# Expert rows added by the scatter into one DRAM row per token

## The diff under test

There is one row of ytab per token. It is preset to x by a second store of each block pair, and the scatters add to it. Each scatter waits until the one in front has landed, since a token's two rows can come from neighbouring tiles. Padding entries now name 128 spare rows behind the table (a row each within a tile), where they were out of bounds before. The zeroing of ytab, the loads of x and of row pairs and the adds of the pairs go. The input x (feats) is loaded during the loop, where xtab was; F and feats change places in the memory.

```diff
-    ytab = nc.dram_tensor("ytab", (2 * N + P, D), F32, kind="Internal").ap()
+    ytab = nc.dram_tensor("ytab", (NPAD + P, D), F32, kind="Internal").ap()
...
-            sp.dma_start(ytab[0:n * P, :].rearrange("(p r) d -> p r d", p=P),
-                         zeros[:, :].unsqueeze(1).to_broadcast([P, n, D])).then_inc(y_zeroed, 16)
-            sp.dma_start(ytab[n * P:2 * N, :], zeros[0:2 * N - n * P, :]).then_inc(y_zeroed, 16)
+            sp.dma_start(ytab[NPAD:NPAD + P, :], zeros[:, :]).then_inc(pads_zeroed, 16)
...
             def store_x(j, s, nb):
                 sp.wait_ge(x_made, j * 2 + (nb + 2))
-                sp.dma_start(xtab[ds(j * (2 * P), nb * P), :].rearrange("(b p) d -> p b d", p=P), pair_x[s][:, 0:nb, :]).then_inc(x_out[s], 16)
+                for a in (xtab, ytab):
+                    sp.dma_start(a[ds(j * (2 * P), nb * P), :].rearrange("(b p) d -> p b d", p=P), pair_x[s][:, 0:nb, :]).then_inc(x_out[s], 16)
...
-                            sp.dma_start(F[:, j * BLK7:(j + 1) * BLK7, :], blocks(xtab, j * BLK7, BLK7)).then_inc(x_in, 16)
+                            n = BLK7 if j < NPC - 1 else BLK7 - 1
+                            sp.dma_start(feats[:, j * BLK7:j * BLK7 + n, :], blocks(x, j * BLK7, n)).then_inc(f_in, 16)
...
-                sp.dma_start(results[g][0:q].rearrange("p b k d -> p b (k d)"), group_of(pairs, g)).then_inc(y_in[g], 16)
-            for g in range(NFG + 1):
-                q, b = group(g)
-                if g < NFG:
-                    sp.wait_ge(y_summed, g // 2 + 1)
-                sp.dma_start(feats[0:q, b], group_of(x, g)).then_inc(f_in[g // 3], 16)
+                sp.dma_start(F[0:q, b], group_of(ytab, g)).then_inc(y_in[g], 16)
...
+                            landed = pool.to_reg(i * 16 + (32 if s > 0 else 16))
+                            pool.wait_ge(tiles_ready, 1)
+                            pool.wait_ge(y_out[(s - 1) % RING], landed)
                             pool.indirect_dma_start(ytab, bass.IndirectOffsetOnAxis(ap=lt[:, s, 1:2], axis=0), yo[:, s, :], None,
-                                                    bounds_check=2 * N - 1, oob_is_err=False
-                                                    ).then_inc(y_out[s], 16)
+                                                    compute_op=ALU.add).then_inc(y_out[s], 16)
...
+            pool.wait_ge(f_in, 16 * (NPC + 1))
             for g in range(NFG + 1):
                 q, b = group(g)
                 v = feats[0:q, b]
-                pool.wait_ge(f_in[g // 3], 16 * len(range(g // 3 * 3, min(g // 3 * 3 + 3, NFG + 1))))
                 pool.tensor_tensor(v, v, gb_s[0:q, 1, :].unsqueeze(1).to_broadcast(list(v.shape)), ALU.add).then_inc(f_ready, 1)
...
+            dve.tensor_scalar(padlist[:, :, 1], padlist[:, :, 1], P - 1, NPAD, ALU.bitwise_and, ALU.bitwise_or)
...
-                dve.tensor_tensor(F[0:q, b], F[0:q, b], results[g][0:q, :, 0], ALU.add)
-                dve.drain()
-                dve.tensor_tensor(F[0:q, b], F[0:q, b], results[g][0:q, :, 1], ALU.add).then_inc(y_summed, 1)
```

More of the change, by code:

```diff
@@ L107, in gnn_kernel @@
         G = big[:, :].rearrange("p (b d) -> p b d", b=NB)
-        F = big[:, 0:NB * D].rearrange("p (b d) -> p b d", b=NB)
+        feats = big[:, 0:NB * D].rearrange("p (b d) -> p b d", b=NB)
         FB = NB * D
@@ L179, in gnn_kernel @@
         b1_s = work[0:NEXP, T5:T5 + H]
[L182 to L187, removed]
+        F = part(0, NB * D).rearrange("p (b d) -> p b d", b=NB)
+        assert T5 + H <= AW + OHW and T5 >= AW and NB * D <= AW + OHW and FB + RING * (HK + 1) * D <= NB * 2 * D
         NWIN = NWT * P
@@ L301, in gnn_kernel @@
         src_in, feats_first, feats_in, weights_in, bases_in, pads_out = sem("src_in"), sem("feats_first"), sem("feats_in"), sem("weights_in"), sem("bases_in"), sem("pads_out")
-        tails_set, lists_set, lists_out, y_zeroed = sem("tails_set"), sem("lists_set"), sem("lists_out"), sem("y_zeroed")
+        tails_set, pads_numbered, lists_set, lists_out, pads_zeroed = sem("tails_set"), sem("pads_numbered"), sem("lists_set"), sem("lists_out"), sem("pads_zeroed")
         iotas, consts, b1_in = sem("iotas"), sem("consts"), sem("b1_in")
@@ L332, in gnn_kernel @@
         x_out = [sem("x_out0"), sem("x_out1")]
-        x_in = sem("x_in")
+        f_in = sem("f_in")
         tables, tables_col, tiles_ready, b1_turned, b1_ready = (
@@ L342, in gnn_kernel @@
             sem("tx_done"), sem("tx_ready"), sem("h_done"), sem("hs_ready"), sem("hT_done"), sem("h1_ready"), sem("tile_done"), sem("y_ready"))
-        y_in, f_in = [sem(f"y_in{g}") for g in range(NFG + 1)], [sem(f"f_in{m}") for m in range(-(-(NFG + 1) // 3))]
-        y_summed, sum_done = sem("y_summed"), sem("sum_done")
+        y_in = [sem(f"y_in{g}") for g in range(NFG + 1)]
+        sum_done = sem("sum_done")
         centred, squared, sq_halved, sq_done = sem("centred"), sem("squared"), sem("sq_halved"), sem("sq_done")
@@ L353, in x_out_total @@
         def x_out_total(parity):
-            return 16 * sum(j % 2 == parity for j in range(NPAIR + 1))
+            return 32 * sum(j % 2 == parity for j in range(NPAIR + 1))
         def res_out_total(m):
@@ L427, in _ @@
             sp.wait_ge(consts, 1)
-            n = N * 2 // P
-            sp.dma_start(ytab[0:n * P, :].rearrange("(p r) d -> p r d", p=P),
-                         zeros[:, :].unsqueeze(1).to_broadcast([P, n, D])).then_inc(y_zeroed, 16)
-            sp.dma_start(ytab[n * P:2 * N, :], zeros[0:2 * N - n * P, :]).then_inc(y_zeroed, 16)
+            sp.dma_start(ytab[NPAD:NPAD + P, :], zeros[:, :]).then_inc(pads_zeroed, 16)
             sp.wait_ge(general_ready, 1)
@@ L503, in _ @@
                         for j in pieces:
-                            sp.dma_start(F[:, j * BLK7:(j + 1) * BLK7, :], blocks(xtab, j * BLK7, BLK7)).then_inc(x_in, 16)
+                            n = BLK7 if j < NPC - 1 else BLK7 - 1
+                            sp.dma_start(feats[:, j * BLK7:j * BLK7 + n, :], blocks(x, j * BLK7, n)).then_inc(f_in, 16)
+                            if n < BLK7:
+                                sp.dma_start(feats[0:TAIL, NB - 1, :], x[(NB - 1) * P:N, :]).then_inc(f_in, 16)
             n_tiles = sp.snap(last)
@@ L511, in _ @@
                 sp.wait_ge(y_out[s], sent)
-            pairs = ytab[0:2 * N, :].rearrange("(n k) d -> n (k d)", k=2)
             for g in range(NFG + 1):
                 q, b = group(g)
-                sp.dma_start(results[g][0:q].rearrange("p b k d -> p b (k d)"), group_of(pairs, g)).then_inc(y_in[g], 16)
-            for g in range(NFG + 1):
-                q, b = group(g)
-                if g < NFG:
-                    sp.wait_ge(y_summed, g // 2 + 1)
-                sp.dma_start(feats[0:q, b], group_of(x, g)).then_inc(f_in[g // 3], 16)
+                sp.dma_start(F[0:q, b], group_of(ytab, g)).then_inc(y_in[g], 16)
             for g in range(NFG + 1):
@@ L534, in _ @@
             pool.memset(padlist[:, :, 0], N)
-            pool.memset(padlist[:, :, 1], 2 * N)
-            pool.memset(padlist[:, :, 2:4], 0).then_inc(lists_set, 1)
+            pool.memset(padlist[:, :, 2:4], 0)
+            pool.iota(padlist[:, :, 1], [[1, NSLOT // P]], base=0, channel_multiplier=NSLOT // P).then_inc(pads_numbered, 1)
             pool.iota(tok_i[:, :, :, 0], [[P, NB], [0, 2]], base=0, channel_multiplier=1)
-            pool.iota(tok_i[:, :, :, 1], [[2 * P, NB], [1, 2]], base=0, channel_multiplier=2).then_inc(iotas, 1)
+            pool.iota(tok_i[:, :, :, 1], [[P, NB], [0, 2]], base=0, channel_multiplier=1).then_inc(iotas, 1)
             def add_bias(j):
@@ L573, in _ @@
                                                 ).then_inc(slow_rows_in, 16)
-            pool.wait_ge(y_zeroed, 32)
+            pool.wait_ge(pads_zeroed, 16)
             for s in range(RING):
-                pool.dma_start(ytab[2 * N + s:2 * N + s + 1, :], zeros[0:1, :]).then_inc(y_out[s], 16)
+                pool.dma_start(ytab[NPAD + s:NPAD + s + 1, :], zeros[0:1, :]).then_inc(y_out[s], 16)
             def send(j, s, nb, valid):
@@ L1159, in _, with over_nodes @@
                     tiles_from(i, 1, None)
-            def over_nodes(ps, ready, a, done, halves=1):
+            def over_nodes(ps, a, done, halves=1):
                 for g in range(NFG + 1):
                     q, b = group(g)
-                    pe.wait_ge(ready, g + 1)
+                    if halves == 1:
+                        pe.wait_ge(y_in[g], 16)
+                    else:
+                        pe.wait_ge(sq_halved, g + 1)
                     for i in range(b.start, b.stop if g == NFG else b.start + BPG // halves):
@@ L1168, in over_nodes @@
                 m.then_inc(done, 1)
-            over_nodes(sum_ps, y_summed, F, sum_done)
-            over_nodes(sq_ps, sq_halved, squares, sq_done, 2)
+            over_nodes(sum_ps, F, sum_done)
+            over_nodes(sq_ps, squares, sq_done, 2)
         @block.vector
@@ L1200, in _ @@
```

(10 more changed lines are left out.)

## The computation

```python
x = gc + (feats @ W_res + b_res)
# _moe_ff(x, ...): top 2 of 64 experts, gates g_s, rows sorted by expert
h1 = gelu(einsum('ecd,edh->ech', h, w1) + b1[:, None, :])
h2 = einsum('ech,ehd->ecd', h1, w2) + b2[:, None, :]
core = zeros((N, D)).at[tok_s].add(g_s[:, None] * y_s)
y = x + core
mean = jnp.mean(y, axis=0)
var = jnp.mean((y - mean) ** 2, axis=0)
r = (y - mean) * rsqrt(var + BN_EPS) * gamma + beta
out = layernorm(feats + r)
```

## Where the time went without the edit

| | us |
|---|---|
| median of 3 runs (1825.3 to 1828.55) | 1827.36 |
| the profiled execution | 1825.11 |
| its span | 1823.3 |

### Its profile

The page is one execution under the profiler, slowest core; times in us unless marked ns, Lnnn a source line. Parts: engine busy times, 40 slices in busy tenths (PEclk is TensorE's granted clock), DMA queues, the critical chain, the costliest instruction groups (busy, mean ns, idle before and its releaser), DMA issues.

```text
span 1823.3 us, 41142 instructions
## 1 busy us (share of the span) xinstructions
PE 1529.3 (84%) x10540; PEld 1161.1 (64%) x10541; DVE 1141.4 (63%) x2354; ACT 956.6 (52%) x1546; POOL 563.5 (31%) x462
## 2 busy tenths in 40 slices
PE   4797566999999999999999984999999999995410
PEld 3676455777777777777777772666666666663310
DVE  6797988677677776777767752333333333335986
ACT  1347448777777777777777751333333333330115
POOL 1657400112112121121211213344444444440671
PEclk9898877999999999999999996999999999998765
DMA  8201344000000000000000005776676567557504
GB/s 252 87 26 43 104 166 148 25 13 12 23 12 23 12 12 23 12 23 12 12 23 12 21 9 161 236 243 212 192 234 208 162 211 239 168 179 266 163 0 141
DMA packets 163469, 187.70 MB, mean 103 GB/s; under 512 B 33364, under 2 KB 131703, under 8 KB 163266
## 3 DMA queue, kind: packets, MB, share of 16 engines
q1 hardware_dynamic: 143666, 149.93, 25.6%
q0 software_dynamic: 18144, 35.99, 6.3%
q10 hardware_dynamic: 1616, 1.28, 0.3%
HBM read 140.89 MB, written 51.34 MB: 105 GB/s over the span
## 4 chain that ended last, share of the span: by engine, by line
PE 66%; DVE 8%; issue 7%; ACT 7%; POOL 3%; SPq 3%; DMA 3%; DVEq 1%; ACTq 0%; POOLq 0%
PE banks L999 27%; PE banks L1107 11%; PE banks L1124 11%; PE banks L987 8%; ACT counts_r L751 4%; PE banks L1116 3%; POOL work L552 2%; POOL work L557 2%; PE banks L1091 2%; DVE big L1603 1%; DVE work L1214 1%; PE banks L1018 1%; DVE big L1634 1%; ACT work L647 1%; DMA big<-ytab 1%
## 5 line engine op out<-in xcount | busy, mean ns | idle before, releaser
L751 ACT CAST counts_r<-banks 128x784 fp32r<-128x784 f32 x392 | 584.5, 1597 | 199.7 <-PE banks L987 194.8
L999 PE MATMUL banks<-parts_r,counts_r 128*128 128x512 f32 x2401 | 617.5, 403 | 25.3 <-ACT counts_r L751 21.4
L999 PEld LDWEIGHTS banks<-parts_r,counts_r 128*128 128x128 f32 x2401 | 435.2, 189 | 128.8 <-issue 45.4
L1214 DVE TENSOR_TENSOR work<-edge,iota_two 128x1024 bf16<-128x1024 bf16 (+1 forms) x784 | 436.4, 623 | 85.0 <-PE banks L987 75.3
L586 POOL DMA_INDIRECT lists<-entry,slot x98 | 116.7, 1191 | 687.6 <-DVEq L1455 637.5
L1124 PEld LDWEIGHTS banks<-big,work 128*128 128x128 f32 x992 | 187.1, 190 | 81.5 <-issue 58.0
L1107 PE MATMUL banks<-work 128*128 x496 | 237.5, 602 | 0.5 <-issue 0.4
L1124 PE MATMUL banks<-big,work 128*128 x992 | 234.8, 379 | 1.1 <-ACT work L818 1.0
L987 PE MATMUL banks<-work 128*128 128x98 bf16 x3136 | 193.5, 210 | 21.6 <-DVE work L1214 9.8
L1557 DVE COPY work<-banks 128x512 f32<-128x512 f32 x124 | 85.7, 692 | 195.4 <-PE banks L1107 195.4
L987 PEld LDWEIGHTS banks<-work 128*128 128x128 bf16 x3136 | 155.8, 98 | 81.8 <-issue 69.3
(11 more groups left out here) (203 smaller groups left out, 1378.9 us busy)
## 6 DMA issues: line engine op xcount, KB each, us to landing
work<-in_L_gnn_w_dram SPq DMA_DIRECT2D x64, 512.0 KB
big<-in_L_gnn_w_dram SPq DMA_DIRECT2D x64, 512.0 KB
ytab<-zeros SPq DMA_DIRECT2D x1, 12416.0 KB
big<-in_L_gnn_b_dram SPq DMA_DIRECT2D x64, 128.0 KB
restab<-big SPq DMA_DIRECT2D x7, 896.0 KB, 4.1
big<-xtab SPq DMA_DIRECT2D x7, 896.0 KB, 10.7
res_mem<-restab SPq DMA_DIRECT2D x24, 256.0 KB, 2.7
xtab<-pair_mem SPq DMA_DIRECT2D x24, 256.0 KB, 2.2
```

Of the source, the lines that this page charges most:

```text
L751: nc.scalar.copy(counts[h][:, :, i * WB * WN:(i + 1) * WB * WN].rearrange("p b (h w) -> p h w b", h=2), built_ps[i % 2][:, :, 0:WB * WV // ...
L999: last = pe.matmul(agg_ps[h], counts[h][:, b, :], parts[:, b, :], start=(b == 0), stop=(b == NB - 1))
L1214: return dve.tensor_tensor(hot, digits.rearrange("p (c t) -> p c t", t=2).unsqueeze(2).to_broadcast([P, c, n, 2]), iota_two[:, 0:n, :].uns ...
```

## Measured

Change in run time: +8.5%.

The changed kernel took 1982.39 us (median of 8 runs, 1977.07 to 1983.65) against 1827.13 us of the kernel before in the same comparison: a ratio of 1.0848, 95% interval 1.0834 to 1.0862. The profiled execution's span is 1979.9 us, 156.6 us longer than before.

The account below looks back on a forecast made before the run. TensorE was taken to pace the expert loop at 4.09 us per tile, with loads, adds, sum and centring bounding the tail. Gains of 17 + 5 + 15 less 7 lost gave 30 us, or 1797 us, range 1780 to 1875.

Parts of the forecast that it names:

- That the chain would be nearly free: Expert loop: waiting for the scatter in front is free under about 4 us issue to landing; perhaps 5 to 10 us lost.
- The size of the landing: Expert loop: an adding scatter takes an estimated 2.5 to 4 us from issue to landing, mostly hidden.
- That buffers absorb single late landings, but not a longer mean: Expert loop: eight buffers and fetches six tiles ahead cover single late landings, not a longer mean; no separate size.
- The tail: After the expert loop: smaller ytab load, missing row adds and earlier bias adds together win 37 us.
- The load of half the bytes and the missing row adds: After the loop: ytab's load halves from 12.8 to 6.4 MB, some 17 us; the last group's row adds save about 4.6.
- The bias adds moved away from the centring: After the loop: GpSimd's bias adds start behind the last scatter, sparing about two of four slow groups and their halvings; 15 us.
- The way to the other side: Expert loop: adding scatters land in 5 us under weight loads, 123 links, 112 us lost, 1902 us; slower overall 0.30.

## Looking back

### Why the prediction was wrong

The main cause, stated outright: every adding scatter waits for the landing of the one in front, and with GpSimd's restart (from that landing to its next scatter's start) such a link takes 4.6 us without weight loads beside it and 6.9 us with them, 5.83 on average over 123 links, where TensorE needs 4.1 us for a tile. The expert loop, from the first scatter to the last, grew from 518.8 to 716.9 us. With two tables used in turn, so that a scatter waits only for the one two in front, the loop with as many adding scatters took 541.1 us and the kernel 1804.01; that kernel leaves out the reading of the second table at the end.

- **That the chain would be nearly free.** This step failed. It said that the chain costs nothing while issue to landing stays under about 4 us, put the adding scatter at 2.5 to 4 us in the steady loop, and took 5 to 10 us of loss. Both halves were off, and the loss was 198.1 us. The limit left out the restart: from a landing to the next scatter's start GpSimd takes 0.80 us, so a landing may last 3.3 us, not 4. The kernel before showed as much already: its last scatter starts at 1650.72 us, 0.84 us after VectorE's multiply ends (`1649.51 0.36 DVE work L1566` in its chain of waits).
- **The size of the landing.** The estimate of 2.5 to 4 us leaned on a plain scatter of 2.12 us with little beside it and a gather of 3.46 us under loads. Measured were 3.80 us for the short landings and 6.09 for the long ones. The add itself costs the difference to a plain scatter in the same chain, which landed in 2.47 and 4.63 us: 1.3 to 1.5 us; the issue by itself is 0.59 us longer (1.58 against 0.99). Weight loads beside it cost another 2.3 us: with weights for the first eight experts only, 115 of 121 landings on the chain were short, and the loop took 590.7 us.
- **Neither part alone does it.** The wait with a plain scatter gave a loop of 550.8 us, the add with a wait for the scatter two in front 541.1, both together 716.9, against 518.8 with neither. A plain chain's links, 3.27 and 5.43 us, lie on either side of TensorE's pace, and at 4.48 us per tile the loop came near that pace; the add lifts both over it. What the mean link has above the pace is paid 123 times.
- **That buffers absorb single late landings, but not a longer mean.** Its second half held and decided the case: fetches six tiles ahead and eight buffers did nothing against links of 5.83 us on average. No run changed the number of buffers.
- **The tail.** It was forecast to win 37 us and won 39.9, but not in the parts named: that the sum came close is luck. The load of half the bytes and the missing row adds were to give 22 us (17, where half of its 36.6 us is 18.3, and 5); from the last scatter's start to the end of the sum over the nodes it is 12.8 (47.6 to 34.8), since that landing takes 1.7 us longer and the sum on TensorE now sets the time there. It ends the path with `1694.19 4.17 PE banks L1167 x18` before and with `1857.90 24.18 PE banks L1163 x98` now, while the loads are over by 1874 us; after 20.3 us without work TensorE did the first 4.1 us of the sum at a granted clock of 0.50, its lower level (1.2 GHz), and from 1866 us on at 1.00. The bias adds moved away from the centring were to give 15 us; from that sum to the end of the sum of squares it is 26.8 (51.0 to 24.2; `1744.30 5.03 PE banks L1167 x18` before, `1903.81 2.44 PE banks L1163 x10` now). With the adds done before the centring starts, every slow centring and halving on the path was spared, three of each, not about two: at 6.51 instead of 2.20 us and 5.44 instead of 1.14 these make 25.8 us. No run moved the adds alone. The Trainium skill, GPSIMD Engine Reference, section Specifications, says that GpSimd's SBUF interfaces are shared with VectorE and contended by VectorE instructions with two SBUF inputs. The traces agree: side by side a centring took 6.52 us and a bias add 5.4 on average, apart 2.2 and 4.0.
- **The way to the other side.** The prediction's rival, a chain of landings at 5 us per link under the weight loads, gave 1902 us. Its mechanism was right and its link too short, as it had no restart and no landing of 6 us: at 5.83 us the time was 1982.39. (Its 4.09 us for a tile is that of the steady stretch; over the whole loop it was 4.22 before, 518.8 / 123.)

The Trainium skill, DMA: Bandwidth & Descriptors, section Rules for kernel authors, says that an accumulating DMA reads its destination and writes it later, and that a write of the same bytes in between is lost, so that the earlier DMA's semaphore has to be waited for. No run here let two adds to one table overlap; two tables are one way to have two in flight that share no bytes.

### What to carry to other kernels

An operation that must wait for its own predecessor makes a chain, and a chain's link is issue to landing plus restart, taken beside the traffic that runs there: set that sum against the loop's pace before anything else, as what lies above it is paid once per turn. A second destination used in turn lets a link last two turns; here it gave back 175.8 of 198.1 us of the loop, and what it costs to add up the two tables at the end was not measured. In a tail that two engines share, moving one engine's work to a time when the other waits for a load can win more than the smaller load itself: here 26.8 us of 39.9.

### What the runs showed that I had not expected

- The times of landing fall into two groups: on the chains 3.6 to 4.0 or 5.0 to 7.7 us with the add (3.80 and 6.09 on average), mostly 2.4 to 2.8 or 4.3 to 5.7 without (2.47 and 4.63). The Trainium skill, DMA: Bandwidth & Descriptors, section Queues, rings and completion order, says that a DMA engine goes round its queues and drains a whole packet of one before it turns to the next. The runs agree in so far as the second group all but goes away with the weight loads (6 of 121 landings on the chain are left); which packet a scatter stood behind they do not show.
- An adding scatter keeps GpSimd for 1.58 us where a plain one of as many rows takes 0.99.
- From the event it waited for to a scatter's start GpSimd takes about as long in all of these kernels: 0.80 us after a landing (1.6 in three links of the changed kernel), 0.84 after VectorE in the kernel before, 0.95 after VectorE with two tables. 0.51 to 0.54 of it is one piece in which the profile shows no wait.
- With two adding scatters in flight single landings on the chain took up to 8.88 us, longer than any on the chains with one in flight (7.66).
